# Transposing the normalized rows by transfers instead of TensorE in a recurrent layer with mixed adapters

## The diff under test

The TensorE transposes, the PSUM bank `pt`, the identity matrix and ScalarE's copies are gone. ScalarE's queue starts one transposing transfer a tile instead, from `xn` in SBUF straight to `xnt` in SBUF. A normalization now waits for the transfer that last read its `xn` buffer, and a chunk's first product waits until all of its transfers have landed (two semaphores, one for each `xn` buffer).

```diff
 TensorE
-            def transposes(t):
-                e.wait_ge(a_norm, t + 1)
-                if t:
-                    e.wait_ge(a_xnt, t)
-                for db in range(NB):
-                    tr = e.transpose(pt[:, db * P:(db + 1) * P],
-                                     xn[t % 2][:, db * P:(db + 1) * P], s_ident[:])
-                tr.then_inc(t_tr, 1)
...
-            e.wait_ge(q_ident, 16)
-            for t in range(TPC):
-                transposes(t)
             for c in range(N_CHUNK):
                 m = c - N_WARM
                 rows = xnt[xnt_slot(c)]
-                e.wait_ge(a_xnt, TPC * (c + 1))
+                e.wait_ge(q_tr[0], 16 * TPC // 2 * (c + 1))
+                e.wait_ge(q_tr[1], 16 * TPC // 2 * (c + 1))
...
-                    if eb % 2 == 0 and c + 1 < N_CHUNK:
-                        transposes(TPC * (c + 1) + eb // 2)
 ScalarE
             def normalize(t):
                 e.wait_ge(g_nmr, t + 1)
                 if t >= 2:
-                    e.wait_ge(t_tr, t - 1)
+                    e.wait_ge(q_tr[t % 2], 16 * (t // 2))
...
-            def keep_transposed(t):
+            def transpose_rows(t):
                 c, tb = divmod(t, TPC)
-                e.wait_ge(t_tr, t + 1)
-                e.copy(xnt[xnt_slot(c)][:].rearrange("p (d t) -> p d t", t=CH)
-                       [:, :, tb * P:(tb + 1) * P],
-                       pt[:].rearrange("p (d t) -> p d t", t=P)).then_inc(a_xnt, 1)
+                e.wait_ge(a_norm, t + 1)
+                e.dma_start_transpose(
+                    out=xnt[xnt_slot(c)][:].rearrange("p (d t) -> p d t", t=CH)
+                    [:, :, tb * P:(tb + 1) * P],
+                    in_=xn[t % 2][:]).then_inc(q_tr[t % 2], 16)
...
             for t in range(TPC):
                 normalize(t)
-                if t:
-                    keep_transposed(t - 1)
-            keep_transposed(TPC - 1)
+                transpose_rows(t)
             normalize(TPC)
...
                     if eb % 2 == 0 and c + 1 < N_CHUNK:
-                        keep_transposed(t)
+                        transpose_rows(t)
```

More of the change, by code:

```diff
@@ L1 @@
 import numpy as np
-import ml_dtypes
 from contextlib import ExitStack
@@ L58, in build_program @@
     d_cst = nc.dram_tensor("cst", [P, N_CST], F32, kind="ExternalInput").ap()
-    d_identb = nc.dram_tensor("identb", [P, P], BF16, kind="ExternalInput").ap()
     d_yt = nc.dram_tensor("yt", [D, TOK], F32, kind="ExternalOutput").ap()
@@ L79, in build_program @@
     s_cst = sb("s_cst", [P, N_CST], F32)
-    s_ident = sb("s_ident", [P, P], BF16)
     s_sel = [sb(f"s_sel{i}", [P, 32], BF16) for i in range(2)]
@@ L99, in build_program @@
     pr = [es.enter_context(nc.psum_tensor(f"pr{i}", [P, CH], F32)) for i in range(2)]
-    pt = es.enter_context(nc.psum_tensor("pt", [P, D], BF16))
     pm = es.enter_context(nc.psum_tensor("pm", [P, CH], F32))
@@ L104, in build_program @@
     q_cst = sem("q_cst")
-    q_ident = sem("q_ident")
+    q_tr = [sem(f"q_tr{i}") for i in range(2)]
     q_x = [sem(f"q_x{i}") for i in range(3)]
@@ L112, in build_program @@
     q_out = [sem(f"q_out{i}") for i in range(4)]
-    t_tr = sem("t_tr")
     t_k = sem("t_k")
@@ L122, in build_program @@
     a_norm = sem("a_norm")
-    a_xnt = sem("a_xnt")
     a_k = sem("a_k")
@@ L399, in _ @@
             e.dma_start(out=s_cst[:], in_=d_cst).then_inc(q_cst, 16)
-            e.dma_start(out=s_ident[:], in_=d_identb).then_inc(q_ident, 16)
             for t in range(1, TPC * N_CHUNK):
@@ L509 @@
     cst[:, C_MASK:C_MASK + 32] = np.tile(np.eye(32, dtype=np.float32), (4, 1))
-    identb = np.eye(P, dtype=np.float32).astype(ml_dtypes.bfloat16)
     if _NC_CACHE is None:
@@ L526 @@
             "wkv": wkv, "wr": wr, "wo": wo, "wsel": wsel,
-            "cst": own, "identb": identb,
+            "cst": own,
         })
```

## The program it belongs to

```python
xn = layernorm(x)                                  # x: (4, 4096, 1024) f32
k, v, r = xn @ Wk.T, xn @ Wv.T, sigmoid(xn @ Wr.T)
kv = k * v                                         # all (4, 4096, 1024)
# over the sequence: wkv = state + exp(time_first) * kv_t
#                    state = exp(-exp(time_decay)) * state + kv_t
s = (r * wkv) @ Wo.T
Wmix = sum_k weights[k] * W[ids[k]]                # 8 of 32 adapters, 1024 x 1024
g = silu(xn @ Wmix.T + sum_k weights[k] * b[ids[k]])
out = x + s * g
```

## Where the time went without the edit

| | us |
|---|---|
| time, median of 3 runs (lowest 460.91) | 461.5 |
| the profiled execution's own time | 461.6 |
| its span on the slowest core | 459.9 |
| TensorE matmul busy | 418.6 (91%) |
| VectorE busy | 275.9 (60%) |
| ScalarE busy | 160.9 (35%) |
| the transposes, TensorE busy (x256) | 21.1 |
| the copies of transposed rows, ScalarE busy (x32) | 32.2 |

### Profiler output for the unedited kernel

The page is one execution under the profiler, slowest core; times in us unless marked ns, Lnnn a source line. Parts: engine busy times, 40 slices in busy tenths (PEclk is TensorE's granted clock), DMA queues, the critical chain, the costliest instruction groups (busy, mean ns, idle before and its releaser), DMA issues.

```text
span 459.9 us, 7142 instructions; the slowest of 8 cores (457.0 to 459.9 us)
## 1 busy us (share of the span) xinstructions
PE 418.6 (91%) x2176; PEld 191.7 (42%) x2176; DVE 275.9 (60%) x493; ACT 160.9 (35%) x214; POOL 64.8 (14%) x129
## 2 busy tenths in 40 slices
PE   0269988998989999999999999999999999999995
PEld 0234444343434444444444444444444444444442
DVE  1417767667667667777777777766774344344343
ACT  2444343454353345444434444422223112212211
POOL 2421312311312321111111122100000000000000
PEclk9999999999999999999999999999999999999999
DMA  7999964998695939547557449930004777876752
GB/s 162 196 198 173 200 152 85 184 182 172 98 182 99 186 100 156 144 57 129 138 63 146 113 68 160 151 128 0 0 2 85 165 143 149 158 152 150 163 97 68
DMA packets 18181, 59.27 MB, mean 129 GB/s; under 512 B 2272, under 2 KB 2272, under 8 KB 15584
## 3 DMA queue, kind: packets, MB, share of 16 engines
q0 software_dynamic: 4032, 25.17, 37.6%
q1 hardware_dynamic: 14112, 33.66, 29.1%
HBM read 75.59 MB, written 8.39 MB: 183 GB/s over the span
## 4 chain that ended last, share of the span: by engine, by line
PE 64%; DVE 11%; issue 9%; POOL 6%; DMA 5%; ACT 3%; DVEq 1%; POOLq 0%; SPq 0%; ACTq 0%
PE pv L162 24%; PE pk L162 13%; PE pr L162 12%; PE pk L217 12%; DVE s_st L234 5%; DMA xbuf<-xw 5%; DVE y_sb L281 4%; POOL s_nmr L429 3%; ACT k_sb L353 2%; POOL s_rstd L426 2%; PE pt L156 1%; PE pm L173 1%; DVE s_mv L239 1%; POOL s_vep L423 1%; ACT xn L324 1%
## 5 line engine op out<-in xcount | busy, mean ns | idle before, releaser
L162 PE MATMUL pk<-xnt,w_kv 128*128 128x512 bf16 x512 | 122.8, 383 | 1.4 <-ACT xnt L330 1.4
L162 PE MATMUL pv<-xnt,w_kv 128*128 128x512 bf16 x512 | 121.5, 380 | 0.0
L275 DVE TENSOR_TENSOR kv_sb<-k_sb,pv 128x512 f32<-128x512 f32 x64 | 44.0, 688 | 68.7 <-ACT k_sb L353 33.6
L281 DVE TENSOR_TENSOR_SCAN y_sb<-s_dec,carry,kv_sb 128x512 f32<-128x512 f32 x64 | 82.3, 1285 | 2.6
L162 PEld LDWEIGHTS pv<-xnt,w_kv 128*128 128x128 bf16 x512 | 50.3, 98 | 61.1 <-issue 1.1
L162 PEld LDWEIGHTS pk<-xnt,w_kv 128*128 128x128 bf16 x512 | 48.2, 98 | 61.0 <-issue 10.1
L324 ACT ACTIVATE xn<-xbuf,s_nmr,s_rstd 128x1024 bf16<-128x1024 f32 x32 | 39.7, 1240 | 76.7 <-POOL s_nmr L429 75.6
L162 PE MATMUL pr<-xnt,w_r 128*128 128x512 bf16 x256 | 60.5, 379 | 0.0
L162 PE MATMUL pv<-outr,w_o 128*128 128x512 bf16 x256 | 60.5, 379 | 0.0
L217 PE MATMUL pk<-xnt,w_m 128*128 128x512 bf16 x256 | 60.5, 379 | 0.0
L234 DVE BATCH_NORM_STATS2 s_st<-xbuf 128x6 f32<-128x512 f32 x64 | 41.1, 684 | 20.8 <-DMA xbuf<-xw 20.5
(11 more groups left out here) (36 smaller groups left out, 221.4 us busy)
## 6 DMA issues: line engine op xcount, KB each, us to landing
wst<-wsel POOLq DMA_DIRECT2D x16, 1024.0 KB, 11.9
xbuf<-xw SPq DMA_DIRECT2D x16, 512.0 KB, 11.1
xbuf<-x SPq DMA_DIRECT2D x16, 512.0 KB, 10.3
xbuf<-xt SPq DMA_DIRECT2D x32, 256.0 KB, 4.9
w_kv<-wkv POOLq DMA_DIRECT2D x8, 512.0 KB, 10.7
yt<-kv_sb SPq DMA_DIRECT2D x16, 256.0 KB, 3.6
yt<-y_sb SPq DMA_DIRECT2D x16, 256.0 KB, 3.7
w_r<-wr POOLq DMA_DIRECT2D x2, 1024.0 KB, 11.4
```

What stands on the lines that cost most here:

```text
L162: mm = e.matmul(bank[:], weights[:, base + db * P: base + (db + 1) * P], moving[:, db * CH:(db + 1) * CH], start=(db == 0), stop=(db == NB ...
L275: e.tensor_tensor(out=kv_sb[n % 2][:], in0=k_sb[n % 2][:], in1=pv[n % 2][:], op=ALU.mult).then_inc(v_kv, 1)
L281: e.tensor_tensor_scan(out=y_sb[n % 2][:, 1:1 + CH], data0=s_dec[:, eb:eb + 1].broadcast_to((P, CH)), data1=kv_sb[n % 2][:], initial=carry ...
```

## Expected

TensorE was taken to end the work, with DMA engines 80% busy in the warm-up chunks. The sum was 461 + 20 + 10 + 8 - 5 = 494 us; the prediction was 492 us, between 442 and 590 us.

## Timing with the edit

Slower: a run takes 20.7% more time than it did.

The changed kernel takes 557.0 us (median of 4 runs, 553.3 to 562.7) against 461.7 us: the ratio is 1.207, with a 95% interval from 1.205 to 1.209. That is 95 us slower.

What follows compares the result with a forecast made beforehand.

Steps and rivals of the forecast that it cites:

- the start: Before chunk 0: the third normalization waits for the first transfer to land, making the start about 10 us later.
- the two parts of the 28: Warm-up chunks: 20 us for added DMA time over 16 tiles, and 8 us for late last tiles at four boundaries.
- What TensorE and ScalarE are spared: TensorE loses transposes and waits, ScalarE 1.0 us of copy a tile; with all of it gained 28 us, giving 434 us.
- the main chunks: The chunks after the warm-up ones: they give back 5 us.
- the landing time: Time until a transfer has landed: 512 KB take 11.1 us and 256 KB 3.7 us in quiet.
- the hand-over of a chunk's last tile: At four warm-up boundaries: the last tile lands too late for the next chunk, 2 us each, 8 us.
- A gap of 5.2 us before the next chunk: Last tile of each chunk: handed over two or three products (5.2 us) before the next chunk, less than a landing.
- A cost by the tile: Warm-up tiles: at 3 us a transfer, each needs 10.0 us of DMA time, 1.25 us more; 20 us over 16 tiles.

## Looking back

### Why the kernel became slower, and where the prediction was wrong

**The main cause, outright.** The first product of a chunk now waits until transfers have landed, and those land late and unevenly where they fly beside the weight, mixing and row loads. TensorE waited 121.7 us for them on the slowest core, counting the first 74.3 us, of which 26.6 us were there before. It is shown by taking the meetings away one by one: with the loads of `w_o` behind the last transfer, and all 32 transfers still there, the kernel took 531.4 instead of 557.0 us; with the first four tiles back on TensorE as well 516.2; with the first twelve, all that fly beside the `w_kv` and `w_r` loads, 486.6; with each chunk's last tile too 471.6. That last ratio, 1.015 (0.986 to 1.045), doesn't say whether anything is left; 15 transposing transfers were still in the kernel, and seven of its eight cores took 455.1 to 457.3 us, no more than before (457.0 to 459.9).

**The direction was right, the size wrong by three times.** The prediction said 492 us, 30 more than before; it was 95 more. On the slowest core the start cost 46.4 us where 10 were counted, and chunk 6 cost 28.0 us where nothing was. The four warm-up chunks cost 22.8 us where 28 were counted, near by luck, as the two parts of the 28 were both wrong (below).

**What TensorE and ScalarE are spared.** That the transposes and the copies leave is true, and worth little: chunks 4 and 5 went from 44.5 and 44.9 to 43.7 and 44.0 us. The prediction allowed 5 us for the main chunks.

**The failed step: the landing time.** The prediction let a transfer land as a plain 256 KB or 512 KB transfer does (3.7 and 11.1 us), and priced the start at 10 us and the hand-over of a chunk's last tile at 2 us. It took the 3.7 us for a landing in quiet, but those are the stores of the last stage, where the DMA engines are 60% busy too (from 330 to 450 us of the kernel before). The minimum of 3.0 us and the median of 7.1 us fit that; the late ones don't. The start cost 46.4 us: there the transfers that mattered took 33.0 and 22.2 us, one behind the other, because with two `xn` buffers the fourth tile is normalized only when the second has landed. The prediction had one such wait, of the third tile for the first. At the warm-up hand-overs TensorE waited 6.35, 13.25, 9.65 and 5.31 us. A gap of 5.2 us before the next chunk was seen rightly as too short, and its price was three to seven times too low.

**A meeting that was not looked for.** The prediction had nothing for chunk 6, where `w_o` and mixing weights are loaded. One transfer there landed after 46.9 us, and the chunk grew from 44.8 to 72.8 us. It is the clearest part of the loss, since moving those loads alone gave back 25.6 us.

**A cost by the tile that isn't there.** The prediction charged 20 us because each tile adds about 3 us to DMA engines that are 80% busy. The size was near (20.8% of 554.4 us over 32 tiles is 3.6 us a tile), the consequence was not. With the first twelve tiles and each chunk's last on TensorE, seven of eight cores needed 34.3 to 34.5 us for chunk 2, with three transposing transfers in it, against 34.4 before, 35.0 to 36.6 us for chunk 3, against 34.7, and 43.5 to 43.9 us for chunks 4 to 6, against 44.5 to 44.9. Chunks 0 and 1 were not measured in this way. The share of busy engines did not set the time; when the one transfer lands that the next product wants did.

**The clock was left out.** After each of those waits TensorE runs slowly at first. The windows of the changed kernel, after the wait that ends at 110.54 us and behind it (core: us, PE, PEld, DVE, ACT and POOL busy, granted clock, DMA share, GB/s):

```profile
110.54:116.73 6.19, 6.19 (x16) 2.21 (x17) 1.12 (x2) 1.93 (x2) 0.85 (x2) 0.55 0.25 58
116.73:122.92 6.19, 6.19 (x30) 2.82 (x29) 4.95 (x10) 0.69 (x1) 1.08 (x3) 1.00 0.37 70
```

The granted clock is 0.55 of full speed on average, so mostly the lower level of 1.2 GHz, for two products that take 6.19 instead of 3.46 us; then it is 2.4 GHz again. Over the kernel the `pk` and `pv` products are busy 13.8 us longer than before (132.6 and 125.5 against 122.8 and 121.5 us). By that, as an estimate, a seventh of the loss is this aftermath.

**How much of it is the transposing.** With plain copies in the same pieces of 256 bytes the kernel took 522.7 us: 61 of the 95 us come with such transfers between the normalization and the product, transposing or not. How much of that is the small pieces isn't shown, as no run has larger ones. The other 34 us come with the transposing: the worst landing is 50.7 us instead of 24.7, an issue can hold ScalarE for 23.67 instead of 0.68 us, and the `w_kv` loads beside it land after 24.4 us at the median instead of 11.1. Two windows of the changed kernel show it, the DMA queues of core 1 from 45 to 60 us and of core 3, the fastest, from 20 to 45 us (queue: packets, MB, share of 16 engines):

```profile
DMA packets 949, 0.90 MB, mean 60 GB/s; under 512 B 775, under 2 KB 775, under 8 KB 949
...
q10 hardware_dynamic: 755, 0.19, 81.3%
```

```profile
DMA packets 3485, 5.10 MB, mean 204 GB/s; under 512 B 2376, under 2 KB 2376, under 8 KB 3485
...
q10 hardware_dynamic: 2249, 0.56, 12.6%
```

A transposing packet of core 1 took 258 ns there (81.3% of 16 engines' 15 us over 755), one of core 3 took 22 ns, and all traffic fell to 60 GB/s. GpSimd's own packets stall too. This is the kernel with the first twelve tiles and each chunk's last on TensorE, its core 1 from 116 to 135 us and its late core 0 from 116 to 144 us:

```profile
q0 software_dynamic: 288, 2.10, 65.4%
...
q10 hardware_dynamic: 1056, 0.26, 7.1%
```

```profile
q0 software_dynamic: 233, 1.74, 78.8%
...
q10 hardware_dynamic: 1055, 0.26, 6.5%
```

A packet of GpSimd's queue (q0) took 0.7 us on core 1 and 1.5 us on core 0, where the longest took 14.6 us; the transposing packets (q10) stayed short on both. Over the eight cores the longest packet of that queue took 15.4 us in the changed kernel, 2.8 us with plain copies and 4.4 us in the kernel before. So what transposing adds is more than a longer queue: single packets stand still. Why one core falls into this and another doesn't isn't settled; no run here tells it. What the runs say is that it came where transposing transfers met loads of GpSimd's queue that follow one another closely, that with the first twelve tiles and each chunk's last on TensorE the meeting with mixing loads passed without it on seven of eight cores, and that moving the `w_o` loads away took it out of chunk 6.

The Trainium skill, DMA: Bandwidth & Descriptors, section Queues, rings and completion order, says that each DMA engine goes round between the queues that have work, one packet at a time. That the same 256 KB land after 3.0 us at best and 7.1 us at the median beside other queues' loads agrees with such sharing. The step from 24.7 us with plain copies to 50.7 us with transposing is not a matter of turns, as the number of packets is nearly the same (33280 and 33792) and the packets themselves took longer. The Trainium skill, Advanced Engine Details and Errata, section X-Bar Transpose (TRN2), has "TRN2 transpose DMAs are as fast as regular DMAs": the medians of 7.1 and 7.0 us agree, the worst cases of 50.7 and 24.7 us do not, and there the measurement decides.

**Moving the meeting is no cure.** With the `w_kv` loads held back until the first four transfers had landed, the first product came at 30.9 instead of 74.3 us, and the kernel took 559.0 us, as the held loads met the next chunk's transfers.

### What to carry to other kernels

Before a transfer replaces on-chip work between two engines, look for the product that waits for it and for every load that will be in flight at that moment: price it by the latest landing beside such loads, not by its bytes or its share of the engines. Give it more slack than that landing, or leave the last piece before each hand-over on the old path; here that alone separated 486.6 from 471.6 us. On a metric of the slowest of eight cores one late transfer on one core is enough: in the traced execution of the kernel of 471.6 us seven cores at 455 to 457 us did not help the one at 470, whose transfer landed after 27.6 us.

### What was not expected of the hardware

- Starting a transposing transfer occupied ScalarE's queue for at least 1.23 us and 1.56 us at the median on the slowest core, and for 9.65, 22.22 and 23.67 us in three of its 32 issues, while a plain copy with the same pieces took 0.60 us, and never over 0.68.
- Transposing packets took 22 ns each on one core and 258 ns on another, in the same kernel and stage, and single packets of GpSimd's queue beside them took up to 15.4 us, against at most 2.8 us beside plain copies.
- The eight cores, which do the same work, had spans from 498.1 to 554.4 us after the change, and 457.0 to 459.9 us before.
